# A 128x256 clear on GpSimd between the scatters of successive pairs, in the first layer's experts

**Profile.** One profiled execution on the slowest core, in us unless ns is written; L12 is line 12 of the kernel. 1 busy time (PEld: TensorE's weight loads), 2 busy tenths in 40 slices (PEclk: granted clock), 3 DMA queues, 4 the chain that ended last, 5 costly groups with the idle time before them and its releaser, 6 DMA issues.

```text
span 1756.3 us, 43979 instructions
## 1 busy us (share of the span) xinstructions
PE 1543.9 (88%) x14968; PEld 1244.4 (71%) x14968; DVE 1334.7 (76%) x2901; ACT 1095.4 (62%) x3516; POOL 1093.3 (62%) x1111
## 2 busy tenths in 40 slices
PE   7999999999999999989968777998985179999966
PEld 6888888888888888866647663565654179998955
DVE  6889999989899989876624444788876258887876
ACT  5888888888888888843325544555551056666610
POOL 5676667676766676746735564657777736666642
PEclk9999999999999999989989987999995589999989
DMA  8400000000000000021245435112223955554456
GB/s 240 129 13 20 20 21 20 20 20 17 14 20 20 20 20 20 8 97 71 87 147 171 142 112 168 49 59 82 77 71 114 321 169 162 164 160 144 130 202 277
DMA packets 103082, 167.67 MB, mean 95 GB/s; under 512 B 20223, under 2 KB 75980, under 8 KB 102480
## 3 DMA queue, kind: packets, MB, share of 16 engines
q1 hardware_dynamic: 77136, 105.37, 19.6%
q0 software_dynamic: 22272, 56.15, 8.7%
q10 hardware_dynamic: 3456, 3.34, 0.6%
HBM read 95.31 MB, written 75.76 MB: 97 GB/s over the span
## 4 chain that ended last, share of the span: by engine, by line
PE 66%; issue 10%; DVE 8%; POOL 7%; DMA 2%; SPq 2%; another core or an unknown queue 2%; ACT 1%; ACTq 1%; DVEq 0%; POOLq 0%
PE layers_banks L321 14%; PE layers_banks L292 13%; PE layers_banks L307 9%; PE layers_banks L888 8%; PE layers_banks L899 5%; PE layers_banks L275 3%; PE layers_banks L281 3%; POOL l_rows_in L1180 3%; PE layers_banks L1270 3%; POOL l_by_token L1008 2%; PE layers_banks L876 2%; PE layers_banks L1283 1%; PE layers_banks L2159 1%; DMA l_rows_in<-layers_arena,l_routing_group_slots 1%
## 5 line engine op out<-in xcount | busy, mean ns | idle before, releaser
L466 POOL TENSOR_TENSOR w_down<-w_down,layers_arena 128x1024 f32<-128x1024 f32 x256 | 483.8, 1895 | 233.1 <-DVE layers_arena L420 232.1
L387 ACT ACTIVATE w_down<-layers_banks,layers_arena 128x256 f32<-128x256 f32 x1024 | 469.5, 499 | 2.4 <-DVE layers_arena L414 2.4
L1008 POOL DMA_INDIRECT l_by_token<-layers_arena x240 | 244.1, 1017 | 189.9 <-issue 112.8
L425 DVE COPY w_down<-layers_banks 128x1024 f32<-128x1024 f32 x256 | 312.3, 1220 | 40.9 <-PE layers_banks L307 36.6
L414 DVE TENSOR_REDUCE layers_arena<-layers_banks 128x4 f32<-128x1024 f32 x256 | 309.5, 1209 | 26.8 <-PE layers_banks L292 26.6
L292 PE MATMUL layers_banks<-layers_arena 64*128 64x256 f32 x2048 | 279.7, 385 | 1.8 <-ACT w_down L387 1.1
L321 PE MATMUL layers_banks<-w_down,layers_arena 128*64 128x256 f32 x2048 | 250.5, 386 | 1.6 <-DVE w_down L425 1.3
L387 ACT ACTIVATION_READ_ACCUMULATOR w_down<-layers_banks,layers_arena 128x1 f32 x1024 | 238.1, 233 | 0.0
L888 PE MATMUL layers_banks<-layers_arena 128*128 128x128 f32 x1600 | 206.4, 282 | 26.1 <-ACT layers_arena L931 20.5
L1180 POOL DMA_INDIRECT l_rows_in<-layers_arena,l_routing_group_slots x192 | 191.0, 995 | 57.6 <-issue 45.6
L307 PEld LDWEIGHTS layers_banks<-ident,w_down 64*128 64x128 f32 x4096 | 169.3, 138 | 77.2 <-issue 71.5
(11 more groups left out here) (227 smaller groups left out, 2567.2 us busy)
## 6 DMA issues: line engine op xcount, KB each, us to landing
layers_arena<-l_rows_in SPq DMA_DIRECT2D x240, 136.0 KB
weights<-l_by_token SPq DMA_DIRECT2D x32, 512.0 KB, 9.5
layers_arena<-in_ctx SPq DMA_DIRECT2D x64, 128.0 KB, 2.8
layers_arena<-l_by_token SPq DMA_DIRECT2D x32, 256.0 KB, 2.7
weights<-in_w_gu SPq DMA_DIRECT2D x16, 512.0 KB
l_rows_in<-zeros SPq DMA_DIRECT2D x1, 4352.0 KB
x_sb<-in_x SPq DMA_DIRECT2D x32, 128.0 KB, 2.5
w_down<-in_w_down SPq DMA_DIRECT2D x1, 4096.0 KB
```

Of the source, the lines that this page charges most:

```text
L387: last = nc.scalar.activation(prob[:, n % 4, c, :], ps_s[:, n % 2, c, :], ACT.Exp, bias=negmax[:, n % 2, c:c + 1], accum_out=sums[:, n % 2 ...
L425: nc.vector.tensor_copy(prob_t[:, n // 2 % 2, n % 2, :, :, :].rearrange("p k c (d s) -> p d (k c) s", d=2), ps_t[:, :, :, :].rearrange("p ...
L466: nc.gpsimd.tensor_tensor(prob[:, n % 4, :, :], prob[:, n % 4, :, :], rsum[:, n % 2, :].unsqueeze(2).to_broadcast([P, 4, A_N]), ALU.mult). ...
L1008: pool.indirect_dma_start(m.by_token, bass.IndirectOffsetOnAxis(ap=place, axis=0), outs[:, r % OUTS, b, :], None, bounds_check=T * m.K - 1 ...
```

**Starting point.**

| what | value |
|---|---|
| measured time, median of 3 | 1707.98 us (1706.27 to 1710.0) |
| span of the profiled execution | 1756.3 us |
| PE / DVE / ACT / POOL busy in the whole span | 88% / 76% / 62% / 62% |
| first layer's experts, 925 to 1045 us: PE / DVE / ACT / POOL busy of 120 us | 94.92 / 52.27 / 63.96 / 70.31 us |
| the same stretch: DMA share, GB/s | 0.46, 144 |
| scatters (L1008), both layers | x240, 1017 ns mean |

**Computes.**

```python
x = x + _L0_xattn_ref(_layernorm(x, axis=-1), ctx_2048, L0_xattn_W_q, ...)
x = x + _L0_ffn_ref(_layernorm(x, axis=-1), L0_ffn_gate_w, L0_ffn_w1, ...)
x = x + _L1_xattn_ref(_layernorm(x, axis=-1), ctx_2048, mask_BxS2_ik0, L1_xattn_Wq, ...)
x = x + _L1_ffn_ref(_layernorm(x, axis=-1), L1_ffn_gate_w, ...)

def _L0_ffn_ref(hidden_states, ...):
    H = 256; E = 16; I = 64; IS = 256; TOP_K = 2
    ...
    routing = jax.nn.softmax(router_logits.astype(jnp.float32), axis=-1)
    topw, sel = jax.lax.top_k(routing, TOP_K)
    topw = topw / jnp.sum(topw, axis=-1, keepdims=True)
    combine = jnp.zeros((T, E), dtype=x.dtype).at[jnp.arange(T)[:, None], sel].set(topw)
    hmid = jax.nn.silu(jnp.einsum('th,eih->tei', x, w1)) * jnp.einsum('th,eih->tei', x, w3)
    hmid = hmid * combine[:, :, None]
    moe_out = jnp.einsum('tei,ehi->th', hmid, w2)
    ...
```

**Patch.** In the first layer (`bias is None`) GpSimd clears a buffer of its own, 128x256 float32, after the two scatters of each pair but the last: 39 clears. Nothing reads the buffer. From the second clear on there is a wait for the one before.

```diff
@@ experts
     dest = ph.sbuf("dest", [P, TAILS, 2])
     weight = ph.sbuf("weight", [P, TAILS, 2])
+    spacer, spaced = ph.sbuf("spacer", [P, H]), ph.sem("spaced")
@@ block.gpsimd
                     .then_inc(rows_stored[r % OUTS], 16)
+
+        def space(r):
+            if r > 0:
+                pool.wait_ge(spaced, r)
+            nc.gpsimd.memset(spacer[:, :], 0.0).then_inc(spaced, 1)
+
         for r in range(NP):
             store(0, r)
+            if bias is None and r + 1 < NP:
+                space(r)
```

**Outcome.** New time over old: 1.0039, so close to no change.

The kernel with the clears takes 1718.33 us (median of 9, 1713.58 to 1719.68), the kernel before, measured beside it, 1711.09 us (median of 9). The ratio is 1.0039, 95% interval 1.0029 to 1.0049: slower by 7.2 us by the medians. The profiled execution of before (span 1756.3 us) was a disturbed one and longer than every timed execution; the kernel before was therefore profiled again, and that trace (span 1709.5 us) is the one to compare with.

The account below looks back on a forecast made before the run. It took GpSimd to wait for VectorE's weighing through most of the first layer's experts, with GpSimd on the path only at the end: 1708.0 + 1.4 for four clears + 0.5 for earlier ones = 1709.9 us, range 1703 to 1720.

Parts of the forecast that it names:

- likeliest case: Whole kernel: 1709.9 us, about 0.1% slower, most clears hidden in GpSimd's idle time; within 0.2% at chance 0.50.
- In the steady part GpSimd doesn't set the pace: First layer's experts, middle: three pairs take 10.38 us, GpSimd idling 2.88 and 2.94 us before each six scatters, awaiting VectorE.
- Most of the 39 clears vanish in the idle time: First layer's experts: of 13.7 us of clears most is hidden, 1.05 us against 2.9 us idle per three pairs.
- The end of the stage pays 1.4 us for four clears: Last five pairs, first layer's experts: scatters run back to back, four clears cost 1.4 us, earlier ones a few tenths.
- A clear takes 0.32 us, 0.35 with some issue: GpSimd, each 128x256 clear: 0.32 us, judged from a 128x272 one of 0.337; 0.35 with issue, 13.7 us for 39.
- The rival, clearly slower: First layer's experts: stalls follow GpSimd's scatters freeing VectorE's buffers, all 39 clears paid, 13.7 us, giving 1721.7; slower 0.30.
- The rival, faster: First layer's experts: spread scatters collide less with row loads, one in ten 2.9 us stalls goes, some 4 us; faster 0.20.

**Why the prediction was right in its range and wrong in its likeliest case.**

The main cause, measured: in the first layer's experts GpSimd never waits once it has begun. In an undisturbed trace of the kernel before, its 80 scatters run back to back, 2.58 us per pair, and each clear lengthens that period by 0.19 us, to 2.77. From the start of the first scatter to that of the last the stage takes 109.27 us with the clears and 101.92 without; 39 x 0.19 = 7.4 us, and the kernel is 7.2 us slower by its medians (1718.33 against 1711.09, ratio 1.0039, 1.0029 to 1.0049). The range held the time, but the mechanism behind the likeliest figure was wrong.

Point by point, the prediction's steps:

- **In the steady part GpSimd doesn't set the pace, other engines do, at 3.46 us per pair.** This step failed. It was read from 10.38 us for three pairs, with 2.9 us of idle time before every six scatters, in a profiled execution with a span of 1756.3 us, while the three timed ones then on hand took 1706 to 1710. In an undisturbed trace of the same kernel (1709.5 us) the stalls are gone, and the stage takes 101.92 us instead of 130.00. 28 of the 47 us by which the two spans differ lay in the very stage that was read. The spans on the page and the times stood side by side, and the difference should have been placed before the stalls were used as slack. Without the stalls VectorE, which weighs each pair before GpSimd scatters it, does so every 2.573 us and GpSimd needs 2.580: the slack per pair is nil and not 0.9 us. What stalled the engines in that execution stays open.
- **Most of the 39 clears vanish in the idle time.** This follows from the step before and fell with it. With clears after the first 20 pairs alone, where nothing near the end could see them, the kernel was 0.21% slower (0.10 to 0.31%) and the stage 3.87 us longer. The prediction put the 35 clears ahead of the last five pairs at 0.5 us; they cost 35 x 0.19 = 6.6.
- **The end of the stage pays 1.4 us for four clears.** That GpSimd's end is on the path there was right: the next stage's loads start 2.1 us after the last scatter's start, and VectorE waits for them. The size was not: four clears between the last five pairs lengthened the stage by 0.86 us. And the end is not special: a clear is paid anywhere in this stage.
- **A clear takes 0.32 us, 0.35 with some issue.** The clear alone took 0.355 us, and as the price of one, 0.35 was nearly twice too high. Between two scatters there are 0.30 us of issue anyway (idle time in which the profile shows nothing that GpSimd waits for), and behind a clear only 0.17 of them remain. The clear also starts 0.03 us before the scatter's recorded end. The added time is 0.355 + 0.17 - 0.03 - 0.30 = 0.19 us. Clears of 16 columns (0.15 us) added nothing, those of 512 (0.57 us) added 0.40 each, which is the same sum.
- **The rival, clearly slower: the stalls follow GpSimd's scatters, which free VectorE's output buffers, and all 39 clears are paid, 1721.7 us.** That all are paid was right; the way was not. There were no stalls, and no engine waits for a buffer: the last weighing starts at 1015.57 us, and the scatter that frees its buffer, eight pairs earlier, started at 1008.18 and needs about 2.1 us to land. The clears are paid because GpSimd itself has no slack. With 0.19 us in place of 0.35 for a clear the sum would have been 1708.0 + 7.4 = 1715.4.
- **The rival, faster: spread scatters collide less with the row loads, and some stalls go.** Nothing of it shows. An undisturbed execution has no such stalls, and scatters of 985 ns are 986 with clears between them.

The forecast's 1709.9 us, 1.9 over before, was about a quarter of the 7.2 us that were measured, and within 0.2% at a chance of 0.50 was the wrong favourite. That the range of 1703 to 1720 held 1718.33 was partly luck. The range was wide because all clears might be paid, but its upper end lay below the 1721.7 that this was priced at. And 3.1 of the 10.3 us between 1708.0 and 1718.33 are only that the kernel before, with more executions, has a median of 1711.09.

A disturbance of other engines isn't the cause either. VectorE's weighing takes 479 ns with the clears and 480 without. The Trainium skill (SBUF — State Buffer, Who interferes with whom) says that a VectorE instruction with at most one SBUF input, outside the modes that use two ports, doesn't contend with GpSimd; this trace agrees for the weighing. The same clears in the second layer, where GpSimd idles 0.78 us before each pair and the period is 3.09 us, left the period at 3.09. Put on VectorE in the first layer (39 x 0.27 us), they cost 0.13 us of stage at most, since VectorE had 41.0 us of idle time there. And with one of the two scatters of each pair left out, so that GpSimd waits for VectorE before nearly every scatter, 39 clears added 0.39 us to the stage instead of 7.35.

A tie is not symmetric. What lengthened GpSimd's period was paid in full. Relief for it bought little: without that second scatter the stage still took 96.42 us, and 4.8 of the 5.5 us gained lay behind VectorE's last weighing. There the last three pairs come 1.4 to 1.8 us apart, faster than GpSimd can scatter two blocks. Before them the other engines need 2.55 to 2.57 us per pair, with GpSimd relieved or loaded.

**What to carry to other kernels.**

Compare the profiled execution's span with the timed runs before a stall in it is taken for slack. Where they differ by more than the change is worth, find out first which stage holds the difference, or have another execution profiled.

Price an inserted instruction by the growth of the period from start to start, not by its duration: here 0.355 us of clear added 0.19 us, and 0.15 us added none.

To see which engine sets the pace, follow the distance between it and the engine that feeds it, pair by pair. With the clears the distance from the end of VectorE's weighing to GpSimd's scatter grew from 1.60 us (third pair) to 8.61 (35th): GpSimd was the slower one. Without them it went from 1.18 to 1.40: a tie. What is left at the end alone misleads. VectorE ended 14.9 us before GpSimd with the clears and 6.7 without, but of the 6.7, 2.3 are a pair's second scatter, which always ends that much after the start of its first, and 3.0 were added by the last three pairs alone.

**What the runs showed of the hardware.**

- Behind an indirect scatter of 128 rows GpSimd started the next one after 0.30 us and a clear at once (0.03 us before the scatter's recorded end). Behind a clear the next scatter followed after 0.16 to 0.19 us, with 16, 256 and 512 columns alike, where it didn't wait for VectorE. Part of the issue of a scatter thus seems to be hidden behind the clear, and a clear of 0.15 us between two scatters was free, 39 times over, even on an engine without slack. The Trainium skill (Perfetto Trace Analysis, GPSIMD Engine Instruction) advises timing GpSimd's instructions by the distance from start to start and not by the reported duration. These traces bear it out: the sum of durations would give 39 x 0.355 = 13.8 us, the starts give 7.35.
- A clear of 16, 256 and 512 columns on GpSimd took 152, 355 and 567 ns, 0.83 to 0.85 ns per column on top of some 140 ns; on VectorE 256 columns took 272 ns.
- With 8.4 MB of zeros written at the start of the kernel, the first layer's experts began 20 us later, although the DMA share ahead of them is 0.13 on the average (0 to 780 us). In the first 250 us it is 0.26, and that is where the fill went: 108 GB/s in place of 76, and TensorE busy 215.65 us in place of 233.71.
